# Two conditioned transformer layers on one core: norm, key diagonal and expert scatters of the attention stage, and the last 32 columns of the MLP's input

## The edit

In the attention stage: (1) The norm's scale and shift are applied before the transposition, with per-token tables broadcast from DRAM (`moda_bc`, loaded for every block), where they were applied after it from per-column tables. (2) ScalarE writes the high parts straight from the transposed PSUM bank (three copies per tile in place of two from SBUF), VectorE the low parts (before: GpSimd), for the norm and for the attention output; the 32 tail columns are no longer copied three times before the transposition. (3) `kbd` is set to zero once per layer, and the 16 diagonal blocks of each token block are written by 16 DMAs of SyncE, where VectorE, GpSimd and ScalarE multiplied by a mask. (4) The projection's bias is a further row of the product, and VectorE multiplies by the gate (before: bias on VectorE, gate on GpSimd). (5) GpSimd's step begins with the scatters, with three blocks at the end; the order of the other engines' steps is rearranged.

```diff
-QK_SB = [0, 1, 2, 3, 4, 6]
+
+QK_ITEMS = [[(K_, 0, 0)], [(K_, 1, 0)], [(K_, 2, KEYS2), (Q_, 2, 0)], [(Q_, 0, 0)], [(Q_, 1, 0)]]
+QK_SB = [0, 1, 2, 4, 5, 6]
...
         def store_gates(sp, l):
-            sp.wait_ge(ada_sb, 5 * l + 5)
+            sp.wait_ge(ada_one, 2 * l + 2)
...
             def scattered(s):
-                q = placed(s)
-                if q is not None:
-                    return [2 * q, 2 * q + 1] if q == NB // 2 - 1 else [2 * q]
-                q = placed(s - 1)
-                return [2 * q + 1] if q is not None and q < NB // 2 - 1 else []
+
+                if placed(s) == NB // 2 - 1:
+                    return [NB - 3, NB - 2, NB - 1]
+                for back in range(2):
+                    q = placed(s - 1 - back)
+                    if q is not None and q < NB // 2 - 1:
+                        return [2 * q + back]
...
+                    def key_blocks(g):
+
+                        h0, h1 = GROUPS[g]
+                        for h in range(h0, h1):
+                            rows = slice((h - h0) * HD, (h - h0 + 1) * HD)
+                            sp.dma_start(kbd[rows, h, :], kT[rows, g, :]).then_inc(kbd_in, 16)
...
+                            ge(sp, s_mm, 4 * L + 4 * b)
+                            for n in range(3):
+                                sp.wait_ge(qk_sb, 6 * L + 6 * b + n + 1)
+                                key_blocks(n)
                         b = at(s, ST_PROJ)
                         if b is not None:
-                            sp.wait_ge(x_attn, 2 * L + 2 * b + 2)
+                            sp.wait_ge(y_gate, 2 * L + 2 * b + 2)
+                            if b + 2 < NB:
+                                gate_load(sp, l, b + 2)
...
+                        b = at(s, ST_LN1)
+                        if b is not None and b + 1 < NB:
+                            sp.wait_ge(ln_x, 2 * L + 2 * b + 2)
+                            mod_load(sp, moda_bc, mod_a[l], b + 1, moda_in)
...
+                    def scatter(b):
+                        pool.wait_ge(pos_done, b // 2 + 1)
+                        pool.wait_ge(ids_done, b + 1)
+                        pool.wait_ge(ln_h, 2 * L + 2 * b + 2)
                         for t in range(2):
-                            pool.wait_ge(ln_u, 2 * L + 2 * b + t + 1)
-                            ut = u[t][:, :, :].rearrange("p s (q k) -> p s q k", q=2)
-                            pool.tensor_tensor(ut, ut, seq_mod(l, 0, b, t), ALU.add).then_inc(ln_v, 1)
+                            for k in range(2):
+                                pool.indirect_dma_start(
+                                    out=rows1, out_offset=bass.IndirectOffsetOnAxis(ap=pos[:, k, 2 * b + t:2 * b + t + 1], axis=0),
+                                    in_=row_tile(b, t), in_offset=None).then_inc(put[b % 4], 16)
...
                     def body(s):
...
+                        for b in scattered(s):
+                            scatter(b)
...
+                    def high(dst, bank, t, done):
+
+                        ts = slice(t * P, (t + 1) * P)
+                        act.activation(dst[:, 0:2, ts], bank[:, 0:2 * P].rearrange("p (s k) -> p s k", s=2), ACT.Copy).then_inc(done, 1)
+                        act.activation(dst[0:TAIL, 4, ts], bank[0:TAIL, 2 * P:3 * P], ACT.Copy).then_inc(done, 1)
+                        act.activation(dst[2 * TAIL:3 * TAIL, 4, ts], bank[0:TAIL, 2 * P:3 * P], ACT.Copy).then_inc(done, 1)
...
+                    def norm_high(s, t):
+                        b = at(s, ST_QK)
+                        if b is not None:
+                            ge(act, qk_mm, 5 * L + 5 * (b - 1))
+                            act.wait_ge(ln_T, 2 * L + 2 * b + t + 1)
+                            high(hs[b % 2], gemm[t], t, h_hi)
...
+                    def low(dst, bank, t, done):
+                        ts = slice(t * P, (t + 1) * P)
+                        dve.tensor_tensor(dst[:, 2:4, ts], bank[:, 0:2 * P].rearrange("p (s k) -> p s k", s=2),
+                                          dst[:, 0:2, ts].bitcast(F32), ALU.subtract).then_inc(done, 1)
+                        dve.tensor_tensor(dst[TAIL:2 * TAIL, 4, ts], bank[0:TAIL, 2 * P:3 * P],
+                                          dst[0:TAIL, 4, ts].bitcast(F32), ALU.subtract).then_inc(done, 1)
...
+                    def ln1(b):
+
+                        dve.wait_ge(moda_in, 32 * (L + b + 1))
+                        ge(dve, ln_T, 2 * L + 2 * b)
+                        for t in range(2):
+                            dve.scalar_tensor_tensor(out=xh[:, t, :], in0=X[:, 2 * b + t, :], scalar=meanvar[0][:, t, 0:1],
+                                                     in1=moda_bc[:, t, D:2 * D], op0=ALU.subtract, op1=ALU.mult).then_inc(ln_xc, 1)
                         dve.wait_ge(ln_rstd[0], L + b + 1)
                         for t in range(2):
-                            ge(dve, h_lo, 4 * L + 4 * (b - 1) + 2 * t + 2)
-                            xn = u[t][:, :, :].rearrange("p s k -> p (s k)")
-                            dve.tensor_scalar(xn[:, 0:2 * P], X[:, 2 * b + t, 0:2 * P],
-                                              meanvar[0][:, t, 0:1], rstd[0][:, t:t + 1], ALU.subtract, ALU.mult).then_inc(ln_xn, 1)
-                            dve.tensor_scalar(xn[:, 2 * P:XCOLS].rearrange("p (r c) -> p r c", r=REP),
-                                              X[:, 2 * b + t, 2 * P:D].unsqueeze(1).to_broadcast([P, REP, TAIL]),
-                                              meanvar[0][:, t, 0:1], rstd[0][:, t:t + 1], ALU.subtract, ALU.mult).then_inc(ln_xn, 1)
...
+                        b = at(s, ST_PROJ)
+                        if b is not None:
+                            dve.wait_ge(gate_in[b % 2], 32 * (NB // 2 * l + b // 2 + 1))
...
+                                ge(dve, x_attn, 2 * L + 2 * (b - 1) + t + 1)
+                                dve.wait_ge(pj_mm, 2 * L + 2 * b + t + 1)
+                                dve.tensor_tensor(y[:, t, :], tbank[t][:, 0:D], gate_bc[:, 2 * (b % 2) + t, :], ALU.mult).then_inc(y_gate, 1)
+                        if 0 in norms:
+                            ln1(norms[0])
+                        if 1 in norms:
+                            ln2(norms[1])
...
-                        def projection(b, t):
-                            ge(dve, x_attn, 2 * L + 2 * (b - 1) + t + 1)
-                            dve.wait_ge(pj_mm, 2 * L + 2 * b + t + 1)
-                            dve.tensor_tensor(y[:, t, :], tbank[t][:, 0:D], bproj_bc[l][:, :], ALU.add).then_inc(y_bias, 1)
...
+                    def transposes(row, bank):
+
+                        for k in range(2):
+                            pe.transpose(bank[:, k * P:(k + 1) * P], row[:, k * P:(k + 1) * P], ident[:, :])
+                        return pe.transpose(bank[0:TAIL, 2 * P:3 * P], row[:, 2 * P:D], ident[:, :])
...
-                        pe.wait_ge(kbd_act, len(KBD_ACT) * (L + b + 1))
-                        pe.wait_ge(kbd_pool, L + b + 1)
+                        pe.wait_ge(kbd_in, 256 * (L + b + 1))
+                        pe.wait_ge(qk_sb, 6 * L + 6 * b + 6)
                         for c, parts in enumerate(SCORE_PARTS):
```

```diff
-                    def repeat_tail(b):
-                        i = b % 2
-                        rows = htok[:, 4 * i:4 * i + 4, :]
-                        pool.wait_ge(rows_in[l][i], 16 * (b // 2 + 1))
-                        ge(pool, rt_mm[l], 3 * (b - 1))
-                        pool.tensor_copy(rows[:, :, PAYLOAD:].rearrange("p t (r c) -> p t r c", c=TAIL),
-                                         rows[:, :, PAYLOAD - TAIL:PAYLOAD].unsqueeze(2).to_broadcast([P, 4, 2, TAIL])).then_inc(rows_tail[l], 1)
...
                             add_rows(b - 1)
-                        if b + 1 < nblk:
...
                         else:
-                            act.activation(hs[i][0:3 * TAIL, 4, :], tbank[0][0:3 * TAIL, :], ACT.Copy).then_inc(m_hi[l], 1)
+                            act.activation(hs[i][0:TAIL, 4, :], tbank[0][0:TAIL, :], ACT.Copy).then_inc(m_hi[l], 1)
+                            act.activation(hs[i][2 * TAIL:3 * TAIL, 4, :], tbank[0][0:TAIL, :], ACT.Copy).then_inc(m_hi[l], 1)
 
...
-                        dve.wait_ge(m_hi[l], 3 * b + k + 1)
+                        dve.wait_ge(m_hi[l], 4 * b + (k + 1 if k < 2 else 4))
                         if k < 2:
                             dve.tensor_tensor(hs[i][:, 2 + k, :], tbank[k][:, :], hs[i][:, k, :].bitcast(F32), ALU.subtract).then_inc(m_lo[l], 1)
                         else:
                             low = hs[i][TAIL:2 * TAIL, 4, :]
-                            dve.tensor_tensor(low, tbank[0][TAIL:2 * TAIL, :], low.bitcast(F32), ALU.subtract).then_inc(m_lo[l], 1)
+                            dve.tensor_tensor(low, tbank[0][0:TAIL, :], hs[i][0:TAIL, 4, :].bitcast(F32), ALU.subtract).then_inc(m_lo[l], 1)
 
...
                         if k == 2:
```

(170 more changed lines are left out.)

445 lines of the change are left out of this document (111 added, 334 removed).

## The program it belongs to

```python
# both layers
shift_a, scale_a, gate_a, shift_f, scale_f, gate_f = split(silu(cond) @ w_ada + b_ada, 6)
h = ln(x) * (1 + scale_a) + shift_a
q, k, v = heads(h @ w_qkv + b_qkv)
o = softmax(q @ k.T * HD ** -0.5) @ v
x = x + gate_a * (o @ w_proj + b_proj)
h = ln(x) * (1 + scale_f) + shift_f
# layer 0
x = x + gate_f * (gelu(h @ w_fc1 + b_fc1) @ w_fc2 + b_fc2)
# layer 1: the two largest of four logits, softmax over the two
gates, experts = top2_softmax(h @ w_gate)
x = x + gate_f * sum(gates[e] * (gelu(h @ w1[e] + b1[e]) @ w2[e] + b2[e]) for e in experts)
```

## Baseline

| | |
|---|---|
| median of 3 runs | 1815.34 us (1810.4 to 1817.6) |
| profiled execution: time, span | 1809.32 us, 1807.6 us |
| busy over the span: PE, DVE, ACT, POOL | 85%, 64%, 39%, 45% |
| key mask on DVE (L552), mean of one over the span | 2.693 us, 32 times |
| issue of two small broadcast loads on SyncE's DMA queue (L567, at 38.98 us) | 1.25 us |

### Profiler output for the unedited kernel

One profiled execution on the slowest core, in us unless ns is written; L12 is line 12 of the kernel. 1 busy time (PEld: TensorE's weight loads), 2 busy tenths in 40 slices (PEclk: granted clock), 3 DMA queues, 4 the chain that ended last, 5 costly groups with the idle time before them and its releaser, 6 DMA issues. The chain is left out here.

```text
span 1807.6 us, 30896 instructions
## 1 busy us (share of the span) xinstructions
PE 1540.2 (85%) x11376; PEld 1308.8 (72%) x11376; DVE 1149.5 (64%) x2495; ACT 703.6 (39%) x1563; POOL 817.6 (45%) x902
## 2 busy tenths in 40 slices
PE   5899999849999979987878765499899999999993
PEld 2677778649999956776766654488788888888893
DVE  3789999857676767796666654245445445455451
ACT  1676666524333346564545430122222222222220
POOL 2567677521111145566666646233343433434442
PEclk9999999969999989898889885699999999999997
DMA  9614345373766410112122152557657667667655
GB/s 289 168 50 145 108 124 143 104 212 95 231 213 217 143 40 15 34 53 75 51 70 67 53 204 82 202 180 252 212 186 263 211 214 242 207 231 251 187 149 138
DMA packets 127061, 276.15 MB, mean 153 GB/s; under 512 B 21728, under 2 KB 95808, under 8 KB 121920
## 3 DMA queue, kind: packets, MB, share of 16 engines
q1 hardware_dynamic: 108064, 241.97, 41.6%
q0 software_dynamic: 17664, 32.06, 7.8%
q10 hardware_dynamic: 1184, 0.15, 0.1%
HBM read 200.38 MB, written 78.48 MB: 154 GB/s over the span
## 5 line engine op out<-in xcount | busy, mean ns | idle before, releaser
L293 PE MATMUL scores<-hs,up 128*128 128x512 f32 (+1 forms) x1701 | 440.0, 398 | 2.8 <-DVE hs L1527 2.8
L293 PEld LDWEIGHTS scores<-hs,up 128*128 128x128 f32 (+1 forms) x1701 | 309.8, 190 | 60.2 <-DVE hs L1527 3.7
L1607 DVE CAST gelu_hi<-gel 128x512 fp32r<-128x512 f32 x243 | 109.7, 451 | 334.7 <-ACT gel L1510 334.1
L1510 ACT ACTIVATE gel<-scores,bup 128x512 f32<-128x512 f32 x171 | 117.8, 689 | 438.9 <-PE scores L293 438.9
L1459 POOL DMA_INDIRECT total<-y,idx x76 | 129.2, 1700 | 210.9 <-DVE y L1561 193.5
L1676 PE MATMUL probT_ps<-dn,gelu_hi 128*128 128x288 f32 x972 | 208.9, 304 | 0.0
L1676 PE MATMUL gemm<-dn,gelu_hi 128*128 128x288 f32 x972 | 204.0, 298 | 0.0
L1676 PEld LDWEIGHTS probT_ps<-dn,gelu_hi 128*128 128x128 f32 x972 | 165.9, 191 | 14.7
L1609 DVE TENSOR_TENSOR gelu_lo<-gel,gelu_hi 128x512 fp32r<-128x512 f32 x243 | 169.1, 696 | 8.4
L293 PE MATMUL gemm<-hs,up 128*126 128x256 f32 (+1 forms) x896 | 132.6, 312 | 45.4 <-POOL hs L707 45.4
L293 PEld LDWEIGHTS gemm<-hs,up 128*126 128x126 f32 (+1 forms) x896 | 125.1, 214 | 49.3 <-POOL hs L707 47.1
(11 more groups left out here) (206 smaller groups left out, 3107.7 us busy)
## 6 DMA issues: line engine op xcount, KB each, us to landing
dn<-dn_d SPq DMA_DIRECT2D x19, 2736.0 KB, 10.2
up<-up_d SPq DMA_DIRECT2D x19, 2304.0 KB, 9.1
rows<-blank SPq DMA_DIRECT2D x33, 588.0 KB, 7.9
mod_bc<-mod_f SPq DMA_DIRECT2D x64, 288.0 KB, 5.6
htok<-rows SPq DMA_DIRECT2D x19, 588.0 KB, 12.5
gate_bc<-gate_a SPq DMA_DIRECT2D x64, 144.0 KB
up_d<-up SPq DMA_DIRECT2D x8, 1152.0 KB, 5.6
up<-upt_d SPq DMA_DIRECT2D x19, 432.0 KB, 9.1
```

The lines of the kernel that those rows point to most:

```text
L293: mm = pe.matmul(dst, stationary(a, rows), moving(b, rows), start=(n == 0), stop=(n == len(PAIRS) - 1))
L1510: act.activation(gel[n % 3][:, :], up_ps[n % 2], ACT.Gelu_apprx_tanh, bias=bias[:, m:m + 1]).then_inc(gelu_sb[l], 1)
L1607: dve.tensor_copy(gelu_hi[n % 3][:, :], gel[n % 3][:, :]).then_inc(g_hi[l], 1)
```

## A guess before measuring

TensorE was taken to wait for GpSimd in layer 1, and VectorE and TensorE to limit layer 0's attention. 50 + 10 + 30 + 12 - 17 = 85 us off gave 1730 us, with 1685 to 1785 us 8 times in 10.

## Timing with the edit

The edit cost 8.0% of the run time.

The changed kernel takes 1959.88 us (median of four runs, 1958.70 to 1968.26), the kernel before 1816.47 us beside it: a ratio of 1.080, 95% interval 1.0754 to 1.0847. It is 143 us slower. The profiled execution of after took 1968.26 us, with a span of 1966.6 us.

The account below looks back on a forecast made before the run.

Parts of the forecast that it names:

- the term of 8 us for steps that wait for the key diagonal: Attention steps: some wait for the key diagonal, counted as 8 us lost in the sum.
- the strongest way to a slower kernel: Attention: scores wait 5 us for 16 key DMAs in 32 steps, 160 us lost, near 1870 us; slower 0.09.
- some 60 us back: Layer 1's attention: low parts leave GpSimd; 50 of 60 us of TensorE waits return, about 10 more beside.
- The 5 us counted against it: End of routing: three blocks of scatters stand there instead of two, 5 us lost.
- the removed repeat on GpSimd: Layer 1's MLP: TensorE's 16 waits, 34.3 us, for GpSimd repeating the tail behind scatter-adds; 30 us gained.
- 0.7 us off a step: Layer 0's attention: VectorE is relieved, TensorE then limits; about 0.7 us a step over 16 steps, 12 us.
- 4 us later: Before the first block: norm tables go through DRAM, 4 us lost.

Follow-up runs that it names:

- the MLP part alone: Kernel before with only the tail transposed once, its high part written to two places by ScalarE, no repeat on GpSimd: 1763.68 us, ratio 0.9663.

## Afterwards

### Why the prediction was wrong

The prediction was 1730 us, 85 us faster than before; the kernel became 143 us slower, at 1959.88 us.

**The main cause is the issue of the 16 small DMAs that write the key diagonal of a block.** Each takes 0.75 us on SyncE's queue, one after the other, 12.0 us a block, and they can only begin when the first key of the block is ready. TensorE had 5.6 us of other work from there to the next scores, so it waited in all 32 steps, 229.9 us, and began its scores at half the clock, which made them 56.6 us longer. With only 3 of the 16 DMAs issued (the keys of the other 13 heads are left out, and TensorE does as many products) the kernel took 1670.04 us: the other 13 DMAs cost some 290 us.

**The step that failed is the term of 8 us for steps that wait for the key diagonal.** It was mis-sized by a factor of 36 (229.9 and 56.6 us). It had no reckoning behind it. The reckoning stood in the prediction's next paragraph, as the strongest way to a slower kernel: 16 issues of 0.6 us a block and, if the scores wait 5 us for them in each of 32 steps, near 1870 us. That was the right mechanism, and a slower kernel of any kind was given a chance of 0.09. What it lacked was the ring through one step: the first key comes after the scores, values, projection and first key product of the step, 14.4 us after the scores begin, and the next scores need all 16 diagonal blocks. 14.4 and 12.0 and 1.2 us make the 27.6 us of a step; 12.0 us of issues against 5.6 us of cover cannot be hidden, whatever the queue's share of use. The issue price was also low: 0.6 us was read from two broadcast loads on the same queue, a key DMA took 0.75. (The pair named with it, at 38.98 us, took 1.30 us; the 1.25 us given for it is the next pair's, at 40.32 us.) The slower clock after each wait was left out.

That it is the issue and not the bytes or the landing is shown twice. With six of the 16 DMAs issued from ScalarE's queue the kernel took 1855.79 us, with the same bytes; with each DMA cut into two halves it took 2352.78 us, again with the same bytes, and 32 issues took 23.83 us against 11.98 us for 16. The Trainium skill, page "DMA: Bandwidth & Descriptors", section "Issuing engines are not separate DMA queues", says that issuing from several engines saves only the time it takes to initiate a DMA, "which is usually small relative to the DMA itself". The first half agrees (104 us saved); the second does not hold for transfers this small, where one issue takes 0.75 us, 16 of them stand one behind the other, and the scores begin 1.2 us after the last.

**Layer 1's attention: right, but for the keys.** The prediction counted some 60 us back, from taking the low parts off GpSimd behind its scatters. In the changed kernel those waits of TensorE are nearly gone (45.1 and 16.2 us became 2.5 and 0.0 in stretches of 300 us). With the key diagonal written by the mask as before, the stage took 435.4 us, 66.7 less than before. With only 3 key DMAs a block it took 398.2, 103.9 less, but there the mask's work is gone too. The 5 us counted against it, for three blocks of scatters in place of two at the end of routing, do not show: TensorE's wait for the first gathered rows there was 26.5 us before and 26.6 after.

**Layer 1's MLP: right, and more than expected.** 30 us were counted for the removed repeat on GpSimd. That part alone, put into the kernel before, made the MLP of layer 1 45 us shorter and the whole 3.4% faster (1763.68 us). The removed wait of 34 us is most of it; the rest is TensorE's busy time in the stage, 580.3 us in place of 591.4 for the same products. No run shows why that fell.

**Layer 0's attention: the step right where no mask is written, the start wrong.** The prediction took 0.7 us off a step. With only 3 of the 16 key DMAs a step is 18.7 us against 19.35, and first to last scores span 283.3 us against 290.9. But the first scores come at 70.6 us instead of 57.2, not 4 us later but 13.4. The first block's norm is 5 us later (its transposes begin at 47.3 us, 41.9 before), near the 4 expected; then VectorE waits for the second block's norm table, which has a single buffer and is loaded behind the set-up's small transfers. In the changed kernel this wait of VectorE in 40 to 100 us reads

```profile
DVE xh L856 <- DMA moda_bc<-mod_a: 13.9, 1, 13.9
```

So with 3 key DMAs a block the stage gains nothing: 394.9 us against 389.8, where 12 us off and 4 on were expected. With the mask put back it takes 421.0 us, with a step of 20.7 us set by VectorE (97.82 us of 100 busy).

Put together, with 3 of its 16 key DMAs the change was some 150 us faster than the kernel before, a bound and no usable kernel, since 13 heads are left out; the other 13 DMAs turned that into 143 us slower. Writing the diagonal with the mask of before, and keeping the rest, gives 1737.97 us against 1821.74 for the kernel before beside it, 84 us faster; the MLP part alone, in the kernel before, made it 58 us faster (1763.68 us).

### What to carry to other kernels

A DMA has a price on the queue that issues it, for these key blocks 0.75 us whether a DMA carries 18 KB or 9 KB; before replacing an engine's work by n small DMAs, multiply n by that price and compare it with the time from the source being ready to its first reader, found by walking one step around its ring. A queue's share of use, or the time to landing of one DMA, does not answer this. When the strongest counter-case uses the same rows as the sum, price both by the same reckoning before giving it a small chance.

### What the runs showed of the hardware

The issue time of these DMAs did not go with their bytes: 16 DMAs of 18 rows of 1 KB took 11.98 us, 32 DMAs of 18 rows of 512 bytes 23.83 us, and SyncE's and ScalarE's queues issued at the same 0.75 us side by side. On SyncE's queue a row store of 512 rows and 588 KB was issued in 0.58 us (half of the 1.15 us for two, in the changed kernel), less than a key DMA of 18 KB:

```profile
186.51 1.15 SPq L582 DMA_DIRECT2D rows<-blank  x2
```

VectorE's mask and GpSimd's mask shut each other out: the one that starts second ends only its own short time after the other's end. With the mask put back, one step of layer 0 on GpSimd, which starts first:

```profile
203.75 2.53 POOL L526 TENSOR_TENSOR kbd<-kT,head_mask 126x1280 f32<-126x1280 f32 x1
```

and on VectorE:

```profile
204.03 3.87 DVE L526 TENSOR_TENSOR kbd<-kT,head_mask 126x1536 f32<-126x1536 f32 x1
```

The fastest of VectorE's 32 masks in that run took 1.745 us, the median 3.874. Waiting for GpSimd's to end (206.28 less 204.03, 2.25 us) and then running alone would make 4.0 us, near the 3.87 seen. In all 21 steps that start in this order VectorE's mask ends 1.6 us after GpSimd's. Early in layer 1 the order is the other way, and it is GpSimd's that is long:

```profile
728.58 1.76 DVE L526 TENSOR_TENSOR kbd<-kT,head_mask 126x1536 f32<-126x1536 f32 x1
```

```profile
728.99 3.53 POOL L526 TENSOR_TENSOR kbd<-kT,head_mask 126x1280 f32<-126x1280 f32 x1 [1.33 <-ACT kT L790]
```

The Trainium skill, page "SBUF — State Buffer", section "SBUF: two separate sides", describes such an exclusive lock between the two engines, held for a whole instruction by the one that starts first; these rows agree with it. So part of what the mask costs VectorE is the moment at which GpSimd runs its own. An estimate from these rows: 2.1 us (3.87 less 1.75) of the 20.7 us step. No run moved GpSimd's mask to test it.
